# Row-half shift products, a later square of g, and rounding work moved between GpSimd and VectorE

### Which function is being tuned?

```python
# attention: hidden_q = layernorm(x), kv_c = ctx_512
q_hk = (hidden_q @ Wq.T).reshape(b, s, H, K)                 # H=16, K=128
q_big = einsum('bshk,hkq->bshq', q_hk, w_kc_q)
kv_rope = kv_c * cos + rotate_half(kv_c) * sin
scores = einsum('bhsr,bhlr->bhsl', einsum('bshq,hqr->bhsr', q_big, W_qr),
                einsum('bld,hdr->bhlr', kv_rope, W_kr))
attn = softmax(scores, axis=-1)
ctx_c = einsum('bhsl,bld->bhsd', attn, kv_rope)
x = x + einsum('bhsd,hkd->bshk', ctx_c, w_kc_kv).reshape(b, s, H * K) @ Wo.T
# feed-forward: h = layernorm(x), 256 -> 1024 -> 256
def bitlinear158(x, w):
    xn = x / norm(x) * sqrt(d)
    xq = clip(round(xn * 127 / max|xn|), -128, 127) / (127 / max|xn|)
    wq = clip(round(w / mean|w|), -1, 1) * mean|w|
    return xq @ wq.T
h = gelu(bitlinear158(h, w1))
x = x + bitlinear158(h, w2)
```

### Which lines change?

- The shift: the two products of a tile had 128 rows each, `em[:, b, :]` against all of `shift`. Now the shift rows of the second group lie in partitions 64 and 65, `em` is one 128x128 tile, and each product uses 64 rows of it: rows 0 to 63 go to the first score bank, rows 64 to 127 to the second.
- In even iterations ScalarE takes the square of g after the two exponentials instead of before them.
- The second weight: GpSimd scaled it with a minimum, then took a maximum and added the rounding constant, then subtracted it, each step in two pieces, over iterations 3 to 5. Now it scales and adds the constant in iteration 3 and subtracts it in 4, and VectorE clips to -1 and 1 and casts to bf16 in iterations 5 and 6.
- Tiles 25, 27, 29 and 31 of g are rounded by VectorE in iteration t+8, in place in g, instead of by GpSimd in iteration t+9. The semaphore of rounded g is split in even and odd tiles.
- VectorE's `finish` always comes after the sums of the exponentials.

```diff
...
 WARM = 16
+SHARED = 24
 KR = 8
...
         bl = sb("bl", [P, HP, D], F32R)
-        em = sb("em", [P, 2, P], F32R)
+        em = sb("em", [P, P], F32R)
         ident = sb("ident", [P, P], F32)
...
                     for gg in range(2):
-                        sp.dma_start(shift[BB * gg:BB * gg + 2, p, :].bitcast(F32).rearrange("b (k s) -> b k s", s=32),
+                        sp.dma_start(shift[BB * gg:BB * gg + 65:64, p, :].bitcast(F32).rearrange("b (k s) -> b k s", s=32),
                                      nmax[:, p, 32 * gg:32 * gg + 32].bitcast(F32)).then_inc(sem[f"shift_rows{p}"], 16)
...
                 def turn_g(t):
-                    sp.wait_ge(sem["g_rounded"], t + 1)
+                    sp.wait_ge(sem[f"g_rounded{t % 2}"], t // 2 + 1)
                     at_least(sp, sem["products"], t - 1)
...
                 query_weights(1)
-                sp.dma_start(em_s[:, :, :].rearrange("p b c -> p (b c)"), consts[:, 2 * DC:2 * DC + 2 * P]).then_inc(sem["em_loaded"], 16)
+                for b in range(2):
+                    sp.dma_start(em_s[64 * b:64 * b + 64, :], consts[b:b + 64, 2 * DC + b * P:2 * DC + (b + 1) * P]).then_inc(sem["em_loaded"], 16)
                 load_x(1)
...
                     pool.wait_ge(sem["g_scale_steps"], 2 * (t + 1))
-                    at_least(pool, sem["g_rounded"], t)
+                    at_least(pool, sem["g_rounded0"], (t + 1) // 2)
+                    at_least(pool, sem["g_rounded1"], t // 2)
                     pool.tensor_scalar(tq[:, :], g[:, t % GB, :], c2[:, t:t + 1], MAGIC, ALU.mult, ALU.add).then_inc(sem["g_scaled"], 1)
-                    pool.wait_ge(sem["g_scaled"], t + 1)
+                    pool.wait_ge(sem["g_scaled"], t + 1 if t < SHARED else SHARED + (t - SHARED) // 2 + 1)
                     at_least(pool, sem[f"gqt_turned{t % 2}"], 16 * (t // 2))
-                    pool.tensor_scalar(qb[:, t % 2, :], tq[:, :], 1.0, -MAGIC, ALU.mult, ALU.add).then_inc(sem["g_rounded"], 1)
+                    pool.tensor_scalar(qb[:, t % 2, :], tq[:, :], 1.0, -MAGIC, ALU.mult, ALU.add).then_inc(sem[f"g_rounded{t % 2}"], 1)

...

-                def ternary_2(step):
-                    for c in range(2):
-                        w = w2_s[:, 4 * c:4 * c + 4, :]
-                        if step == 0:
-                            pool.wait_ge(sem["w_mean_steps"], 8)
-                            pool.tensor_scalar(w, w, wscale[:, 1:2], 1.0, ALU.mult, ALU.min).then_inc(sem["w2_rounded"], 1)
-                        else:
-                            pool.wait_ge(sem["w2_rounded"], 2 * step - 1 + c)
-                        if step == 1:
-                            pool.tensor_scalar(w, w, -1.0, MAGIC, ALU.max, ALU.add).then_inc(sem["w2_rounded"], 1)
-                        if step == 2:
-                            pool.tensor_scalar(w2q[:, 4 * c:4 * c + 4, :], w, 1.0, -MAGIC, ALU.mult, ALU.add).then_inc(sem["w_ternary"], 1)
+                def round_2(c, step):
+                    w = w2_s[:, 4 * c:4 * c + 4, :]
+                    if step == 0:
+                        pool.wait_ge(sem["w_mean_steps"], 8)
+                        pool.tensor_scalar(w, w, wscale[:, 1:2], MAGIC, ALU.mult, ALU.add).then_inc(sem["w2_rounded"], 1)
+                    else:
+                        pool.wait_ge(sem["w2_rounded"], c + 1)
+                        pool.tensor_scalar(w, w, 1.0, -MAGIC, ALU.mult, ALU.add).then_inc(sem["w2_rounded"], 1)

...
                         norm_x(pool, n + 5)
-                    if n % 2 == 0 and tile(n - 9):
+                    if n % 2 == 0 and 0 <= n - 9 < SHARED:
                         g_round(n - 9)
...
                         ternary_1()
-                    if 3 <= n < 6:
-                        ternary_2(n - 3)
+                    if n in (3, 4):
+                        round_2(0, n - 3)
+                        round_2(1, n - 3)

...
                         act.wait_ge(sem["norm_steps"], norm_count(t // 2))
-                        at_least(act, sem["g_scaled"], t - GB + 1)
+                        at_least(act, sem[f"g_rounded{t % 2}"], (t - GB) // 2 + 1)
                         at_least(act, sem["g_maxima"], t - GB + 1)
...
                         square_x(n - 4)
-                    if tile(n - 8):
+                    if n % 2 and tile(n - 8):
                         square_g(n - 8)
...
                         exp(n, 1)
+                    if n % 2 == 0 and tile(n - 8):
+                        square_g(n - 8)
                     if turns(n):
...
                     for b in range(2):
-                        pe.matmul(SB[b], em[:, b, :], shift[:, u % 2, :], start=False, stop=True, skip_group_check=True).then_inc(sem["shifted"], 1)
+                        rows = slice(64 * b, 64 * b + 64)
+                        pe.matmul(SB[b], em[rows, :], shift[rows, u % 2, :], start=False, stop=True, skip_group_check=True).then_inc(sem["shifted"], 1)

...

+                def g_round(t):
+                    gt = g[:, t % GB, :]
+                    dve.wait_ge(sem["g_scale_steps"], 2 * (t + 1))
+                    dve.wait_ge(sem["g_squared"], t + 1)
+                    dve.tensor_scalar(gt, gt, c2[:, t:t + 1], MAGIC, ALU.mult, ALU.add).then_inc(sem["g_raised"], 1)
+                    dve.wait_ge(sem["g_raised"], (t - SHARED) // 2 + 1)
+                    dve.wait_ge(sem["g_rounded1"], t // 2)
+                    dve.wait_ge(sem["gqt_turned1"], 16 * (t // 2))
+                    dve.tensor_scalar(qb[:, 1, :], gt, 1.0, -MAGIC, ALU.mult, ALU.add).then_inc(sem["g_rounded1"], 1)
+
                 def finish(t):
...
                         dve.tensor_scalar(w1_s[:, :, :], w1_s[:, :, :], -1.0, MAGIC, ALU.max, ALU.add).then_inc(sem["w_rounded"], 1)
+
+                def clip_2(c):
+                    dve.wait_ge(sem["w2_rounded"], c + 3)
+                    dve.tensor_scalar(w2q[:, 4 * c:4 * c + 4, :], w2_s[:, 4 * c:4 * c + 4, :], 1.0, -1.0, ALU.min, ALU.max).then_inc(sem["w_ternary"], 1)

...
                 a_lo(1)
-                dve.wait_ge(sem["em_loaded"], 16)
-                dve.tensor_copy(em[:, :, :], em_s[:, :, :]).then_inc(sem["em_set"], 1)
+                dve.wait_ge(sem["em_loaded"], 32)
+                dve.tensor_copy(em[:, :], em_s[:, :]).then_inc(sem["em_set"], 1)
                 at_out(1)
...
                         g_scale(n - 8)
-                        if n % 2 == 0 and tile(n - 10):
-                            finish(n - 10)
+                        if n % 2 and n - 8 >= SHARED:
+                            g_round(n - 8)
                     if n in (0, 2):
...
                         ternary(n)
+                    if n in (5, 6):
+                        clip_2(n - 5)
                     if 2 <= n < 12:
...
                         quadrant_sum(n, 1)
-                    if tile(n - 10) and (n % 2 or not tile(n - 8)):
+                    if tile(n - 10):
                         finish(n - 10)
...
                         b_lo(0)

...
```

More of the change, by code:

```diff
@@ L144, in build @@
         at_s = sb("at_s", [P, HP, D], F32, [late - 2 * 2 * 512 * 4])
-        em_s = sb("em_s", [P, 2, P], F32, [ffn - 2 * D * 4 - KC * P * 4])
+        em_s = sb("em_s", [P, P], F32, [ffn - 2 * D * 4 - KC * P * 4])
         at = [ffn]
@@ L180, in build @@
         names += """x_scale_steps x_scaled x_rounded hidden gelu_done g_squared g_maxima
-            g_scale_steps norm_steps g_scaled g_rounded products outputs kvt_turned kvt_copied""".split()
+            g_scale_steps norm_steps g_scaled g_raised g_rounded0 g_rounded1 products outputs kvt_turned kvt_copied""".split()
         sem = {n: ctx.enter_context(nc.semaphore(n)) for n in names}
```

### What does the profiler show before the change?

How to read it: one execution, slowest core, us unless ns; L and a number is a source line. 1 busy time by engine, 2 the same in 40 slices (tenths; PEclk the granted TensorE clock), 3 DMA queues, 4 the chain that set the end, 5 groups by cost and what they waited for, 6 DMA issues and landing times. The chain is left out here.

```text
span 435.7 us, 8866 instructions
## 1 busy us (share of the span) xinstructions
PE 385.8 (89%) x2870; PEld 279.5 (64%) x2870; DVE 308.4 (71%) x653; ACT 258.2 (59%) x477; POOL 292.1 (67%) x419
## 2 busy tenths in 40 slices
PE   8799988885999999999999999999999997677553
PEld 7577656664667677777777777777777664465221
DVE  0444768675579878888888888787969698866551
ACT  1136365342386858686868686868686767555450
POOL 1205807999176687869695959595958576859882
PEclk9869999999799999999999999999999999999885
DMA  8974354442323224343443434344334344453344
GB/s 215 383 248 193 100 147 124 123 123 65 97 62 74 64 64 111 86 100 92 95 106 82 110 76 110 94 93 108 80 99 88 81 104 127 60 133 86 72 110 96
DMA packets 65533, 48.81 MB, mean 112 GB/s; under 512 B 50384, under 2 KB 55888, under 8 KB 65104
## 3 DMA queue, kind: packets, MB, share of 16 engines
q1 hardware_dynamic: 64880, 44.72, 40.9%
q10 hardware_dynamic: 608, 3.54, 2.4%
HBM read 31.98 MB, written 4.46 MB: 84 GB/s over the span
## 5 line engine op out<-in xcount | busy, mean ns | idle before, releaser
L428 POOL TENSOR_TENSOR cl<-cr,ch 128x512 fp32r<-128x512 f32 x64 | 80.5, 1281 | 81.8 <-ACT ch L564 81.7
L548 ACT ACTIVATE qf<-ps 128x512 f32<-128x512 f32 x64 | 37.9, 592 | 76.8 <-PE ps L706 76.8
L768 PE MATMUL hps<-bh,ch 128*128 128x256 f32 x256 | 75.7, 296 | 1.4 <-POOL cl L428 1.4
L704 PE MATMUL ps<-xh,ah 128*128 128x256 f32 x256 | 75.1, 293 | 0.3 <-ACT qf L548 0.3
L769 PE MATMUL hps<-bl,ch 128*128 128x256 f32 x256 | 71.5, 279 | 0.0
L706 PE MATMUL ps<-xh,al 128*128 128x256 f32 x256 | 71.5, 279 | 0.0
L770 PE MATMUL hps<-bh,cl 128*128 128x256 f32 x256 | 71.4, 279 | 0.0
L705 PE MATMUL ps<-xl,ah 128*128 128x256 f32 x256 | 71.4, 279 | 0.0
L704 PEld LDWEIGHTS ps<-xh,ah 128*128 128x128 f32 x256 | 48.1, 188 | 17.9 <-issue 17.0
L800 PE MATMUL hps<-w2q,qt 128*128 128x256 bf16 x256 | 36.3, 289 | 19.8 <-DMA qt<-qb 19.2
L579 ACT ACTIVATE g<-ps,scl 128x512 f32<-128x512 f32 x64 | 41.1, 684 | 20.5 <-PE ps L790 20.2
(11 more groups left out here) (131 smaller groups left out, 847.2 us busy)
## 6 DMA issues: line engine op xcount, KB each, us to landing
rb<-rinv_d SPq DMA_DIRECT2D x64, 256.0 KB, 4.0
xs<-x SPq DMA_DIRECT2D x8, 512.0 KB, 4.2
out<-yo SPq DMA_DIRECT2D x32, 128.0 KB, 3.6
wq_s<-wq SPq DMA_DIRECT2D x2, 1024.0 KB, 14.6
w_s<-w_t SPq DMA_DIRECT2D x2, 1024.0 KB, 7.4
wo_s<-wo_t ACTq DMA_DIRECT2D x1, 2048.0 KB, 7.7
wk_a<-wk_t SPq DMA_DIRECT2D x2, 512.0 KB, 7.4
kvs<-kvn SPq DMA_DIRECT2D x8, 128.0 KB, 4.2
```

Source lines behind the costliest of these rows:

```text
L428: pool.tensor_tensor(cl[:, u % 2, :, b * S:(b + 1) * S], cr[:, :, b * S:(b + 1) * S], ch[:, u % 2, :, b * S:(b + 1) * S].bitcast(F32), ALU ...
L704: pe.matmul(o, ah[:, c, cols], xh[:, k % 2, c, :], start=(c == 0), stop=False)
L768: pe.matmul(O[:, 0:D], c_h, bh[:, hp, :], start=(hp == 0), stop=False)
```

### How long did it take before?

| What | Value |
|---|---|
| median time of three runs | 437.57 us |
| profiled execution, its own time | 437.54 us, span 435.7 us |
| busy: TensorE, weight load | 385.8 us (89%), 279.5 us |
| busy: VectorE, ScalarE, GpSimd | 308.4, 258.2, 292.1 us |
| 200 to 300 us: TensorE, VectorE, ScalarE, GpSimd busy | 100.00, 82.08, 73.93, 74.41 us, clock 1.00 |
| 75 to 105 us: TensorE, GpSimd busy | 25.70, 28.56 us, clock 1.00 |
| 105 to 115 us: TensorE, GpSimd busy | 6.12, 4.77 us, clock 0.66 |
| 400 to 436 us: TensorE, GpSimd busy | 17.34, 24.00 us |
| VectorE on w1 (128x2048 f32): scale and min; max and add | 2.24 us; 1.22 us |
| GpSimd on one tile of g (128x1024): scale and add; subtract | 1.12; 1.05 us |
| the two shift products of a tile, timeline at 259.85 us | span 0.62 us, one alone 0.396 us (median) |
| the eight context matmul records after them | first four start at 260.40 to 260.43, the other four at 260.88 to 260.90 us |
| TensorE's waits for ScalarE's exponentials | 3.2 us in all |

### What did the forecast say?

TensorE's own work was taken to set the pace between 200 and 300 us, with waits near 105 us and at the end. Savings of 7 + 7 + 4 = 18 us take 437.6 to about 420 us, range 411 to 429.

### Faster or slower?

Faster: a run takes 3.2% less time than it did.

The changed kernel takes 421.09 us (median of four runs, 419.37 to 423.03); the kernel before, with a further run beside it, has a median of 435.90. The ratio is 0.968, 95% interval 0.963 to 0.973: 14.8 us by the medians. The profiled execution took 420.88 us (span 419.1).

The account below looks back on a forecast made before the run.

Parts of the forecast that it names:

- the other two steps: Second weight's rounding moved off GpSimd, 7 us, and VectorE rounding late tiles of g at the end, 4 us.
- The step on the shift: Each tile's two shift products on TensorE: the halves overlap, one 0.24 us slot per tile goes, 7 us counted.
- The step on the second weight: Near 75 to 105 us: 12.5 us leave GpSimd, x is rounded sooner, TensorE's 4.79 us wait goes; 7 us.
- the 3 us for the low clock: After the wait near 105 us: clock of 0.66 in the next ten microseconds, about 3 us removed with the wait.
- The step on the end: TensorE's 19.2 us wait for turned g: VectorE rounds in parallel, last rounding 2 us sooner, earlier pairs help; 4 us.
- The square: Later square of g: changes little, as TensorE's waits for exponentials sum to 3.2 us.

### Why the prediction of 420 us came true although one of its steps failed

The time of 421.09 us is close to the forecast 420 and inside 411 to 429, and this is in part luck. The forecast took 18 us off 437.57; with one more run the kernel before has a median of 435.90, and the change gave 14.8. Of the 18, the 7 us for the shift were not there, while the other two steps, put at 11 us, measured 11.1 us together and 13.3 as the sum of each undone alone. The forecast started 1.67 us too high and took off 3.2 too much, and these errors partly cancel. The remaining 1.5 to 3.7 us of the gain these runs assign to no part.

**The main cause.** Two moves off GpSimd made the kernel faster. With the second weight's rounding put back alone the kernel took 428.29 us (ratio to the kernel before 0.985, 0.978 to 0.992), with the rounding of the last odd tiles of g put back alone 426.15 us (0.982, 0.977 to 0.986), against about 419.9 us for the whole change on that chip (0.968, 0.963 to 0.973): 7.4 and 5.9 us. Both lie clear of the whole change. In the traces 4.3 us of the first lie between the shift products of tiles 5 and 8, where the long wait was, and 4.2 us of the second at the end. With these two moves (and the later finish) alone on the kernel before, the ratio was 0.974, 11.1 us.

**The step on the shift failed.** The prediction said that the pair of shift products would overlap and that a 0.24 us slot would go from each tile, 7 us in all. The overlap is there: with both products on one row half 0.66 us passed from the first of them to the next product, with two halves 0.43, with one product left out still 0.43. The saving is not. The prediction put the change of the array's shape at nothing, and it costs about what the slot saves. The 64-row products have another shape than the 128-row products ahead of them and the 64x64 products behind, and at each change there is a gap: the shift starts 0.21 us after a query product where the step is 0.12, and 0.20 us pass behind its single slot of 0.23, whether 64x64 or full-width products follow. Before, the full-width pair took 0.47 us to the next product where that was full-width too, and 0.55 where the 64x64 context products followed: one gap, of 0.08 us.

Per tile that gives 0.64 us instead of 0.67 where contexts follow, 0.97 instead of 1.00 from the first feed-forward product where that stands ahead of the shift, and 0.64 instead of 0.59 where the full-width transpositions of kv follow. Over four tiles the gain is 3 x 0.03 − 0.05 = 0.04 us, about 0.3 us over 32. From the shift of tile 12 to that of 27 the changed kernel takes 158.65 us and, with the shift alone as before, 158.38. By its whole time the latter kernel took 422.2 us, ratio 0.974 (0.969 to 0.980): 2.6 us above the whole change, with intervals that overlap. A loss of 7 us would have made it 0.984.

The Trainium skill, page "TensorEngine Tiling (Array Packing)", section "Key Properties", says that a change of the tiling mode, though not of the tile, drains TensorE; by that rule, the trace agrees, with gaps of 0.09 us into the 64x128 shape and 0.20 us out of it. The weight loads fit as well: within one shape the shift's load started 0.12 us ahead of its product, after a change only with it. Why the gap out of 64x128 is 0.20 us and that out of the full width 0.08 is not shown. The prediction had read the context products' common start as if a pair could be had alone, where they are eight records long and pay for the shape once.

**The step on the second weight held in its mechanism, but its size is not shown in full.** It said that 12.5 us would leave GpSimd and that the 4.79 us wait for the shift rows, with some 3 us of low clock behind it, would go: 7 us. (The terms as given, 4.8 + 3 − 0.5, are 7.3.)

GpSimd's two slow steps went from 3.7 to 1.1 us a piece; from the shift of tile 5, x was turned 4.1 us sooner, the wait vanished, and the stretch from tile 5 to 8 became 5.56 us shorter. When the move was undone, the wait came back with 4.50 us, the granted clock between 105 and 115 us fell to 0.83, and the stretch was 4.3 us longer. So hardly any of the 3 us for the low clock is seen: the stretch lost its 4.79 us wait and 0.8 us more. The 7.4 us of the whole time are near the 7 predicted, but 2.1 of them lie ahead of the first shift product, where the code is the same. VectorE's clips took 1.69 us a piece on average where 0.6 to 1.1 was predicted. The trace puts the difference down to GpSimd rather than to the clip's own work, though no run tests it alone: the first clip began while GpSimd worked and was done 0.55 us after GpSimd's operation ended, and GpSimd's next one took 0.91 us where its median is 0.48. The Trainium skill, page "GPSIMD Engine Reference", section "Engine selection", calls GpSimd roughly line-rate for elementwise work with one input; this case agrees for multiply and add (1.05 to 1.13 us for 1024 elements a partition) and differs for the forms with a minimum or maximum (3.65 to 3.71 us), and the measurement decides.

**The step on the end was right in kind and somewhat small.** It said 4 us, with 2 us for the last rounding. Undone alone it was worth 5.9 us, of which 4.2 show between the last shift and the last second product (55.22 against 51.02 us). VectorE needs 0.77 + 0.77 us for a tile, GpSimd 1.12 + 1.05, and the last tile no longer waits on GpSimd behind the small operations for the norms: its rounding ended 1.51 us behind its scale, against 3.92 with GpSimd.

**The square** was expected to change little: with it and the shift as before the ratio was 0.974, as with the shift alone as before, so no effect of it is seen.

**What stays open.** In the profiled pair 2.66 us of the difference lie ahead of the first shift product, with a granted clock of 0.54 before and 1.00 after between 20 and 30 us. Five kernels with the same code up to there reached that product between 41.97 and 44.64 us, so these 2.66 us are no proof of anything in the change. The 2.12 us between the shift products of tiles 8 and 31 (243.10 before, 240.98 after) came back in no run: whichever part was put back, and with shift and square both as before, the stretch took 239.65 to 241.10 us with the pair intact. The later place of finish is the one part that all these kernels share. It was not tried alone, so it may have a share in the gain, also in the 11.1 us of the two moves.

### What carries over to other kernels?

A pair of half-height matmuls that stands alone between matmuls of other shapes can give back what it saves: price the change of shape on each side, here 0.09 and 0.20 us where the full-width pair had 0.08 or nothing, against the slot of 0.23 us. On an engine that is off the critical path, look for the in-order queue behind it: a few slow GpSimd steps held back a transfer that stood ahead of the one TensorE needed. And try taking minimum and maximum off GpSimd where VectorE has room, in a place where GpSimd is not in the middle of its own work.

### What did the runs show of the hardware that was not expected?

- Two 64-row fp32r products of 512 columns on different row halves and banks start together and hold their rows for 0.23 us; the 0.20 us behind them do not shrink when one of them is left out.
- GpSimd took 3.71 us for scale-and-minimum and 3.65 us for maximum-and-add on 128x1024 fp32, 1.13 and 1.05 us for multiply-and-add forms.
- VectorE took 1.65 and 1.74 us to clip (minimum, maximum) 128x1024 fp32 into bf16, both times begun within an operation of GpSimd, and GpSimd's operations beside them grew too (0.91 us instead of 0.48, 2.98 instead of 2.53). Multiply-and-add of the same size into bf16 took 0.77 us. The one place where VectorE took a maximum with GpSimd idle, on 128x2048 fp32, needed 1.22 us.
